# A gated recurrent layer: state products per head, w's rank product by token halves, diagonal by predicated copy, another order

## The diff under test

The state products read `St` directly, head by head, on 32x64 tiles, in two passes with a wait between them; `spread` and `Sx` go. w's rank product is made for two token halves on two column tiles; its tanh is taken once in full precision and `w_proj` multiplies it in full precision by weights with zeros in the other half; `split_w` goes. The diagonal goes into `PT` by a predicated copy on VectorE from PSUM, with a cleared `PT` to begin with, and `level` 0 waits for that copy. The order of the steps is another on all engines; of the order only TensorE's last part is shown here.

```diff
             def w_tanh(n, p, _):
-                act.activation(wst[:, :], front_ps[:, 0:T], ACT.Tanh).then_inc(wsth_ready, 1)
-                wait(act, wst_ready, p)
-                act.activation(wt[:, :], front_ps[:, 0:T], ACT.Tanh).then_inc(wt_ready, 1)
+                act.activation(wt[:, :], front_ps[:, 0:HT], ACT.Tanh).then_inc(wt_ready, 1)
...
-            def diagonal_in(n, p, _):       # GpSimd
-                pool.wait_ge(p0_ready, n)
-                wait(pool, o_psum[1], p)
-                pool.tensor_tensor(PT[:, :, :], ident_q[:, :].unsqueeze(1).to_broadcast([P, CH, Q]),
-                                   p0[:, :].unsqueeze(2).to_broadcast([P, CH, Q]), ALU.mult)
...
-            def diagonal_out(n, p, _):      # VectorE
-                dve.tensor_copy(p0[:, :]..., back_ps[:, :]...[:, :, 0:CH // 2]).then_inc(p0_ready, 1)
+            def diagonal_put(n, p, _):      # VectorE
+                dve.wait_ge(diag_psum, n)
+                wait(dve, o_psum[1], p)
+                dst = PT[:, :, :].rearrange("p (b g) m -> p b g m", b=2)
+                src = back_ps[:, :]...[:, :, 0:CH // 2].unsqueeze(3).to_broadcast([P, 2, CH // 2, Q])
+                msk = ident_q[:, :].unsqueeze(1).unsqueeze(1).to_broadcast([P, 2, CH // 2, Q])
+                dve.copy_predicated(dst, msk, src).then_inc(diag_done, 1)
...
-            def spread(n, p, _):
-                for h in range(NH):
-                    q = slice(DK * h, DK * h + DK)
-                    last = dve.tensor_copy(Sx[q, :, h % HP, :], St[q, :, :])
...
             def w_rank(n, p, _):
-                project(front_ps[:, 0:T], ww1_s, 0).then_inc(w1_psum, 1)
+                for a in range(HB):
+                    for b in range(2):
+                        last = mm(front_ps[b * GLR:(b + 1) * GLR, 0:HT],
+                                  [(ww1_s[:, a, 0:GLR], yy[:, 0, a * T + b * HT:a * T + (b + 1) * HT])],
+                                  start=a == 0, stop=a == HB - 1)
             def w_proj(n, p, _):
-                mm(front_ps[:, 0:T], [(ww2_h[:, :], wst[:, :]), (ww2_l[:, :], wst[:, :])])
+                for b in range(2):
+                    last = mm(front_ps[:, b * HT:(b + 1) * HT], [(ww2_z[:, b, :], wt[:, :])])
...
             def level(n, p, _, l):          # l == 0
-                    pe.wait_ge(p0_ready, n)
+                    pe.wait_ge(diag_done, n)
...
             def attend_states(n, p, _):
-                pe.wait_ge(sx_ready, n)
+                pe.wait_ge(st_ready, carried)
-                for i in range(1, NQ):
-                    for hp in range(2):
-                        last = mm(back_ps[j * Q:(j + 1) * Q, col:col + P],
-                                  [(RK[pair, 0, i * Q:(i + 1) * Q], Sx[pair, i - 1, :, :]...)], ...)
+                for k in range(HP):
+                    if k:
+                        pe.wait_ge(inter_first, n)
+                    for i in range(1, NQ):
+                        for hp in range(2):
+                            h = hp * HP + k
+                            last = mm(back_ps[j * Q:(j + 1) * Q, col:col + DV],
+                                      [(RK[head, 0, i * Q:(i + 1) * Q], St[head, i - 1, :])], ...)
...
             def last():                     # TensorE
...
                 do(diagonal, ROWZ)
-                do(ffn2, ROWZ, 6)
                 do(level, ROWZ, 0)
                 do(level, ROWZ, 1)
                 do(level, ROWZ, 2)
+                do(ffn1, ROWZ, 7)
                 do(level, ROWZ, 3)
                 do(level, ROWZ, 4)
-                do(ffn2, ROWZ, 7)
                 do(level, ROWZ, 5)
                 do(k_transpose, ROWZ)
                 do(updates, ROWZ)
+                do(ffn2, ROWZ, 6)
                 do(attend_states, ROWZ)
                 do(attend, ROWZ, 0)
                 do(attend, ROWZ, 1)
+                do(ffn2, ROWZ, 7)
```

More of the change, by code:

```diff
@@ L604, in first @@
                 do(k_out, ROW1)
+                do(z_tanh, ROW0)
                 do(kt_out, ROW0)
@@ L607, in first @@
                 do(gelu, ROW1, 7)
+                do(x_out, ROW2)
+                do(x_high, ROW2)
+                do(o_square, ROW0, 0)
+                do(v_out, ROW1)
                 do(o_square, ROW0, 1)
[L609 to L613, removed]
+                do(o_affine, ROW0, 0)
                 do(o_affine, ROW0, 1)
                 do(g_tanh, ROW1)
-                do(o_affine, ROW0, 0)
-                do(gelu, ROW2, 0)
+                do(expand, ROW1, 0)
                 do(y0_high, ROW2)
                 do(z_out, ROW1)
[L620 to L638, removed]
-            def body(A, F, K):
+            def body(A, F, K):
+                do(gelu, F, 0)
+                do(expand, K, 1)
+                do(xp_tanhs, F)
+                do(xpw_tanhs, F)
+                do(gelu, F, 1)
+                do(gelu, F, 2)
+                do(expand, K, 2)
+                do(gelu, F, 3)
+                do(expand, K, 3)
+                do(w_tanh, F)
+                do(gelu, F, 4)
+                do(expand, K, 4)
+                do(decay, F)
+                do(r_out, F)
+                do(expand, K, 5)
+                do(gelu, F, 5)
+                do(k_out, F)
+                do(kt_out, K)
+                do(z_tanh, K)
+                do(gelu, F, 6)
                 do(gelu, F, 7)
@@ L652, in body @@
                 do(y0_high, A)
[L653 to L672, removed]
-            def last():
+            def last():
+                do(gelu, ROWZ, 0)
+                do(expand, ROWY, 1)
+                do(xp_tanhs, ROWZ)
+                do(xpw_tanhs, ROWZ)
+                do(gelu, ROWZ, 1)
+                do(gelu, ROWZ, 2)
+                do(expand, ROWY, 2)
+                do(gelu, ROWZ, 3)
+                do(expand, ROWY, 3)
+                do(w_tanh, ROWZ)
+                do(expand, ROWY, 4)
+                do(gelu, ROWZ, 4)
+                do(expand, ROWY, 5)
+                do(r_out, ROWZ)
+                do(decay, ROWZ)
+                do(gelu, ROWZ, 5)
+                do(k_out, ROWZ)
+                do(kt_out, ROWY)
+                do(z_tanh, ROWY)
+                do(o_square, ROWY, 0)
+                do(v_out, ROWZ)
                 do(o_square, ROWY, 1)
-                do(v_out, ROWZ)
-                do(o_square, ROWY, 0)
+                do(o_affine, ROWY, 0)
+                do(o_affine, ROWY, 1)
                 do(expand, ROWZ, 0)
-                do(o_affine, ROWY, 1)
-                do(o_affine, ROWY, 0)
+                do(gelu, ROWZ, 6)
                 do(expand, ROWZ, 1)
-                do(gelu, ROWZ, 7)
+                do(g_tanh, ROWZ)
                 do(expand, ROWZ, 2)
-                do(g_tanh, ROWZ)
                 do(expand, ROWZ, 3)
@@ L818, in first @@
                 do(k_step, ROW1, 1)
[L819 to L829, removed]
-            def body(A, F, K):
-                do(ln_power, A)
+            def body(A, F, K):
+                do(h_low, F, 3)
+                do(k_step, K, 2)
+                do(mix_sum, F, 1)
+                do(k_step, K, 3)
+                do(h_low, F, 4)
+                do(mix_sum, F, 2)
+                do(ln_power, A)
+                do(k_step, K, 4)
+                do(k_step, K, 5)
+                do(h_low, F, 5)
+                do(mix_sum, F, 3)
+                do(mix_sum, F, 4)
                 do(h_low, F, 6)
-                do(mix_sum, F, 4)
                 do(h_low, F, 7)
@@ L844, in body @@
                 do(k_step, F, 1)
[L845 to L855, removed]
-            def last():
+            def last():
+                do(k_step, ROWY, 2)
+                do(mix_sum, ROWZ, 1)
+                do(k_step, ROWY, 3)
+                do(h_low, ROWZ, 3)
+                do(k_step, ROWY, 4)
+                do(mix_sum, ROWZ, 2)
+                do(k_step, ROWY, 5)
+                do(mix_sum, ROWZ, 3)
                 do(mix_sum, ROWZ, 4)
+                do(h_low, ROWZ, 4)
+                do(h_low, ROWZ, 5)
+                do(o_power, ROWY, 0)
                 do(o_power, ROWY, 1)
-                do(o_power, ROWY, 0)
-                do(h_low, ROWZ, 6)
-                do(diagonal_in, ROWZ)
                 do(k_step, ROWZ, 0)
                 do(k_step, ROWZ, 1)
-                do(h_low, ROWZ, 7)
+                do(h_low, ROWZ, 6)
                 do(k_step, ROWZ, 2)
@@ L996, in decays @@
                         .then_inc(D_ready, 1)
-            def diagonal_out(n, p, _):
+            def diagonal_put(n, p, _):
+                once(dve, zeros_ready, n)
+                dve.wait_ge(masks_ready, 1)
                 dve.wait_ge(diag_psum, n)
-                wait(dve, diag_done, p)
-                dve.tensor_copy(p0[:, :].rearrange("p (b g) -> p b g", b=2),
-                                back_ps[:, :].rearrange("p (b x) -> p b x", b=2)[:, :, 0:CH // 2]).then_inc(p0_ready, 1)
+                wait(dve, o_psum[1], p)
```

(205 more changed lines are left out.)

141 lines of the change are left out of this document (62 added, 79 removed).

## What the kernel has to compute

```python
xn = layernorm(x)
xp = tanh((xn + delta * mu0) @ W_x0.T)            # 5 groups of rank 32
mus = einsum('blnr,hnr->blnh', xp, W_x2) + x_bias # token-shift mixes for r, w, k, v, g
w = tanh((xn + delta * mu_w) @ W_w1.T) @ W_w2.T + b_w2
r, k, v, g = (xn + delta * mu_i) @ W_i.T
w = -exp(w)
for t: o_t = r_t (S + u * k_t v_t);  S = exp(w_t) * S + k_t v_t   # 4 heads, 32 x 64 state
s = (groupnorm(o) * silu(g)) @ W_o.T
ffn = gelu(xn @ sign(w1).T * alpha1 + b1) @ sign(w2).T * alpha2 + b2
out = x + s * silu(ffn)
```

## The kernel as it stood

| | before |
|---|---|
| median of 3 runs | 864.72 us (863.89 to 864.85) |
| profiled execution: time, span | 865.13 us, 863.3 us |
| PE (TensorE) busy | 783.5 us, 91% |
| DVE (VectorE) busy | 704.6 us, 82% |
| ACT (ScalarE) busy | 639.8 us, 74% |
| POOL (GpSimd) busy | 536.5 us, 62% |
| mean granted TensorE clock | 0.978 |

### One profiled run, no edit

One profiled execution on the slowest core, in us unless ns is written; L12 is line 12 of the kernel. 1 busy time (PEld: TensorE's weight loads), 2 busy tenths in 40 slices (PEclk: granted clock), 3 DMA queues, 4 the chain that ended last, 5 costly groups with the idle time before them and its releaser, 6 DMA issues. The chain is left out here.

```text
span 863.3 us, 23466 instructions
## 1 busy us (share of the span) xinstructions
PE 783.5 (91%) x8512; PEld 432.6 (50%) x8512; DVE 704.6 (82%) x1237; ACT 639.8 (74%) x1046; POOL 536.5 (62%) x392
## 2 busy tenths in 40 slices
PE   1889898999999999999999999999999999999755
PEld 1344544546464554646455454646455464645433
DVE  5878878888888988878898888889888888887543
ACT  5688586796868789686868869686887968686441
POOL 1559548385775848477575847657584856756321
PEclk9999999999999999999999999999999999999857
DMA  9200002030200203030020203011020302001100
GB/s 327 79 25 26 2 21 79 2 99 0 85 13 20 77 4 93 0 97 0 24 73 9 88 0 97 0 54 43 14 84 0 97 0 78 19 18 55 47 4 25
DMA packets 41115, 40.60 MB, mean 47 GB/s; under 512 B 6400, under 2 KB 39936, under 8 KB 40576
## 3 DMA queue, kind: packets, MB, share of 16 engines
q1 hardware_dynamic: 40512, 36.05, 13.8%
q10 hardware_dynamic: 576, 4.19, 1.2%
HBM read 23.45 MB, written 8.39 MB: 37 GB/s over the span
## 5 line engine op out<-in xcount | busy, mean ns | idle before, releaser
L722 POOL TENSOR_TENSOR hl<-hf,hh 128x512 f16<-128x512 f32 x128 | 170.9, 1339 | 116.4 <-ACT hf L426 116.3
L443 ACT ACTIVATE Rx<-RK 32x256 f32<-32x256 f32 x384 | 160.7, 418 | 23.8 <-DVE RK L1029 16.1
L733 POOL TENSOR_TENSOR yy<-yt,xnT 128x1024 f32<-128x1024 f32 x80 | 160.3, 2004 | 5.3 <-DVE yt L946 5.3
L946 DVE SCALAR_TENSOR_TENSOR yt<-front_ps,xb_s,delta 128x512 f32<-128x512 f32 x160 | 111.8, 739 | 21.3 <-PE front_ps L1350 21.2
L426 ACT ACTIVATE hh<-hid_ps,b_s,alpha 128x512 f16<-128x512 f32 x128 | 99.3, 776 | 32.3 <-PE ffn_ps L1350 27.9
L763 POOL TENSOR_TENSOR rs<-ss,minus_half 128x8 f32<-128x8 f32 x32 | 56.2, 1772 | 90.0 <-DVE ss L1060 90.0
L1016 DVE COPY_PREDICATED PT<-masks_s,back_ps 128x512 f32<-128x512 uint8 x96 | 87.4, 910 | 28.8 <-PE back_ps L1350 27.4
L1350 PE MATMUL hid_ps<-xh,sign 128*128 128x512 f16 x256 | 97.8, 382 | 9.4 <-POOL xl L756 8.6
L426 ACT ACTIVATE hf<-hid_ps,b_s,alpha 128x512 f32<-128x512 f32 x128 | 99.2, 775 | 0.0
L1350 PE MATMUL ffn_ps<-hh,sign 128*128 128x512 f16 x256 | 98.2, 384 | 0.0
L1350 PE MATMUL ffn_ps<-hl,sign 128*128 128x512 f16 x256 | 97.9, 382 | 0.0
(11 more groups left out here) (122 smaller groups left out, 1567.9 us busy)
## 6 DMA issues: line engine op xcount, KB each, us to landing
xt<-in_x SPq DMA_DIRECT2D x16, 512.0 KB, 4.1
xres<-in_x SPq DMA_DIRECT2D x16, 512.0 KB, 3.8
out_y<-xres SPq DMA_DIRECT2D x16, 512.0 KB, 3.1
xps<-xph SPq DMA_DIRECT2D x128, 32.0 KB, 1.8
xps<-xpl SPq DMA_DIRECT2D x128, 32.0 KB, 1.8
Rx<-in_w_cols ACTq DMA_DIRECT2D x1, 1024.0 KB, 7.1
w_stage<-in_w_rows ACTq DMA_DIRECT2D x1, 1024.0 KB, 9.7
yy<-in_w_cols ACTq DMA_DIRECT2D x1, 1024.0 KB, 11.9
```

The costliest lines, as they stand in the source:

```text
L443: last = act.activation(dst, src, ACT.Copy)
L722: pool.tensor_tensor(hl[:, m % 2, :], hf[:, m % 2, :], hh[:, m % 2, :], ALU.subtract)\
L733: pool.tensor_tensor(yy[:, o % 2, :].rearrange("p (a t) -> p a t", a=HB), yt[:, o % 2, :].rearrange("p (a t) -> p a t", a=HB), xnT[:, :, 1 ...
L946: last = dve.scalar_tensor_tensor(yt[:, o % 2, a * T:(a + 1) * T], front_ps[:, a * T:(a + 1) * T], xb_s[:, a, k:k + 1], delta[:, a, :], AL ...
```

## Forecast, written ahead of the run

The prediction took TensorE to bound the kernel: 864.7 us minus 2 (TensorE's work), 3 (tail) and 4 (idle time recovered by the new order) gave about 856 us, range 845 to 869.

## Measured

The kernel needs nearly the same time, 0.29% more.

| | before | after |
|---|---|---|
| median (8 runs each) | 864.31 us (862.05 to 865.70) | 865.47 us (863.82 to 867.37) |
| ratio, 95% interval | | 1.0029 (1.0015 to 1.0042) |
| profiled execution: time, span | 865.13, 863.3 us | 863.82, 862.0 us |
| PE, DVE, ACT, POOL busy | 783.5, 704.6, 639.8, 536.5 us | 784.2, 708.2, 627.7, 488.4 us |

The change costs 0.3%, where 1% of gain was forecast. The profiled execution after is the fastest of its eight, so the two spans are used to find where time moved, not how much the change is worth.

A forecast was written before the change was run, and what follows sets the result against it.

The forecast's parts named there:

- TensorE is the bound: Middle rows: TensorE busy 530.65 of 550 us, about 1.8 us idle per row; other engines' savings pay only there or in the tail.
- w's rank product saves 0.9 us, its projection costs 0.5, the two passes 0.3: TensorE's work per row: these three changes net minus 0.1 to 0.2 us, about 2 us in all.
- The tail gives 3 us: Tail: the 2.48 us state copy goes, less 0.4 us for split products; one second-layer product leaves the level chain; 3 us.
- A quarter of the idle time comes back: Middle rows: the new order recovers a quarter of TensorE's idle time, 4 us.
- VectorE loses the copy and the w split: VectorE's load: these two go, while the predicated copy adds at most the 1.90 us of GpSimd's multiply.
- The strongest way to a slower end: Level 0 waits for the predicated copy, 1 us late in each of 16 rows: about 875 us; slower given 0.24.

## Afterwards

### Why the prediction was wrong

The main cause of the outcome: in the new order VectorE, working through its steps in order, comes to the layer norm's statistics before the load of x has landed, and the chain through that load sets the row. It waits 1.0 to 1.6 us for the load in most rows and 2.7 and 3.2 us in two early ones (25.4 us in all, 4.3 before). With that load alone issued earlier, from ScalarE's queue, the changed kernel took 856.31 us, 0.9911 of before, instead of 865.47 us, 1.0029 of before; issued 43 us into the row instead of 31, in the kernel before, it made VectorE wait 5.5 to 6.1 us a row and the kernel took 945.96 us.

By the two profiled executions the middle rows lost 4.1 us, where the forecast had them gain; the time up to the third row's state products, which no term covered, fell by 2.2 us, and the tail by 3.2 us. The load issued early gave back 4.2 us up to the third row's products and 3.7 us in the middle.

Point by point:

- *TensorE is the bound, so other engines matter only through its idle time.* The busy share was right and misleading. TensorE's idle time is the waits of a chain that runs through all engines. In the old order the state products per head alone made rows of 49.72 us; with w by halves besides, which took 0.38 us a row off TensorE and left VectorE 36 us less busy in all than before (668.4 us), a row took 49.69 us, as before the change.
- *w's rank product saves 0.9 us, its projection costs 0.5, the two passes 0.3, net minus 0.1 to 0.2 us a row.* By the start of the next step the rank product went from 1.88 to 1.08 us, the projection from 0.44 to 0.97, the state products from 1.24 to 1.67: net plus 0.16. The column tiles overlap as forecast; the terms are up to 0.13 us off, all in one direction, and so the sign of the sum is wrong: 2.6 us more over 16 rows where 2 us less were summed.
- *The tail gives 3 us, mostly since the copy of the state goes.* From the state products of the last row but one to the end it gave 3.2 us (66.0 to 62.8); with the state products alone changed, in the old order, 1.9 us (64.1).
- *A quarter of the idle time comes back, 4 us over the middle.* This is the step that failed. The middle rows went from 49.69 to 50.10 us, and TensorE's idle time over 550 us of them rose from 19.35 to 23.9 us: a new wait, for the load of x, took the place of the idle time that was to come back. Nothing in the profile before said which idle time a lighter engine frees; the order of the steps, left uncosted, had to be read for new waits, and the place of the statistics against the landing of the load could be estimated: in the trace of before the load was issued at 431.71 us and landed some 4.1 us later, the statistics began at 440.99 us, and the step behind which the new order puts them (the `r_step` between levels 3 and 4) ended at 435.03 us, ahead of the landing.
- *VectorE loses the copy and the w split.* It lost them (39.1 and 12.9 us), took the predicated copy (20.8 us), and gave the rest back: its busy time rose from 704.6 to 708.2 us. Steps moved beside GpSimd's work grew longer (another, of 4 columns, which had stood beside such work, shrank from 1,033 to 208 ns). The groups of the layer norm's application before and after (busy us, mean ns of one):

```profile
L895 DVE TENSOR_SCALAR xt<-xt,meanvar,rstd 128x256 f32<-128x256 f32 x64 | 22.1, 409 | 1.6 <-POOL rstd L741 1.2
```

```profile
L873 DVE TENSOR_SCALAR xt<-xt,meanvar,rstd 128x256 f32<-128x256 f32 x64 | 55.8, 932 | 1.2 <-POOL rstd L732 1.2
```

  The first decay product likewise went from 418 to 1,278 ns. Before, the application ran while GpSimd was idle; after, it runs beside a subtraction and a sum on GpSimd. In one row the sum began at 442.14 us and took 2.04 us, and the second of the four steps began at 442.25 and took 2.08. The Trainium skill says in "SBUF — State Buffer", section "SBUF: two separate sides", that VectorE and GpSimd share one port pair, which a GpSimd instruction, or a VectorE one that needs both of its ports, holds for its whole length while the other waits; the trace agrees, with 390 ns for the shortest of these steps and 2,087 for the longest, which is as long as such a sum. The stretch alone does not set the row: with the statistics and the application moved later on VectorE the application took 1.37 us for its four steps, and a row 50.54 us.
- *The strongest way to a slower end: the levels wait for the predicated copy, 875 us if the new order recovers nothing.* The size was right, for the case that was named: all new steps in the old order took 875.25 us, and 859.61 us without the predicated diagonal. The place was only in part: level 0 itself waits little (3.8 us in all), and most of the loss is in the waits of the later levels, whose selects VectorE brings later. The new order hides the copy (with an eighth of it left the row was 50.11 us, against 50.1) but brought the wait for the load.

That the forecast of 856 us is what the kernel with the early load measured is luck: there the middle rows are still 49.79 us, none shorter than before, and against the kernel before the gain lies in the first rows (6.4 us) and in the tail (3.5 us). What sets a row at 49.8 us is not settled: moving the stretched application behind the states, on top of the early load, made rows 50.02 us.

### What to carry to other kernels

When engines run fixed orders against each other, an engine's freed time may be worth nothing, as here, until the wait that ends last in a row is named; walk one row back from the bottleneck's last idle gap, through queues and transfers too. When a step that reads a transfer is moved up, look when that transfer lands and what is issued ahead of it in its queue. What a step costs that is moved from an idle engine to a busy one hangs on its place in the order: here a copy of 1.30 us made the row 1.21 us longer in one order and was hidden in another.

### What the runs showed of the hardware

- A queue's small transfers delay what stands behind them: 16 rank copies were issued in 10.3 us, about 0.64 us each, more than the 4.2 us from issue to landing of the 512 KB load that waited behind them. Issued from another engine's queue, 14.4 instead of 31.4 us into the row, the load made the kernel 9 us faster (865.47 to 856.31 us); 10.3 of these 17 us are the issue of the copies. The Trainium skill says in "DMA: Bandwidth & Descriptors", section "Issuing engines are not separate DMA queues", that another issuing engine saves only the sequencer's time, usually small beside the transfer; here the 10.3 us of issue ahead of the load were more than its own 4.2 us.
- Splitting 28 records of 128 columns on 64x64 tiles into two passes of 28 records of 64 columns on 32x64 tiles, with the same columns in all, took TensorE from 1.24 to 1.67 us, start to start; the second pass starts 0.84 us after the first, 0.16 us of it a wait between the two.
- The predicated copy of 128x1024 on VectorE, from PSUM with a broadcast source, took 1.30 us, 1.27 ns an element of a partition, less than GpSimd's multiply of the same size at 1.91 us.
